# Decoder layer pair on one core: the last MoE expert worked batch by batch, the second self-attention begun on the first batch, and its output projection in f16 parts

**Profiler page.** How to read it: one execution, slowest core, us unless ns; L and a number is a source line. 1 busy time by engine, 2 the same in 40 slices (tenths; PEclk the granted TensorE clock), 3 DMA queues, 4 the chain that set the end, 5 groups by cost and what they waited for, 6 DMA issues and landing times.

```text
span 509.1 us, 12379 instructions
## 1 busy us (share of the span) xinstructions
PE 454.2 (89%) x4396; PEld 318.5 (63%) x4396; DVE 372.3 (73%) x1005; ACT 287.0 (56%) x618; POOL 122.3 (24%) x203
## 2 busy tenths in 40 slices
PE   3779878887787998599999999999999999999897
PEld 1234556666663766347676676677676767888756
DVE  3757858998767799677767778686777777447666
ACT  3752325564346796377767667676776766313460
POOL 5050000270014467102322243132311211111200
PEclk9979879998987999699999999999999999998999
DMA  7298914500000130100100000000000000000001
GB/s 214 59 98 98 101 14 140 181 4 1 0 2 23 41 103 1 32 1 1 32 4 1 1 15 15 0 0 0 0 0 0 1 1 3 1 2 1 1 0 42
DMA packets 15616, 15.74 MB, mean 31 GB/s; under 512 B 1348, under 2 KB 12859, under 8 KB 15579
## 3 DMA queue, kind: packets, MB, share of 16 engines
q1 hardware_dynamic: 15579, 15.24, 14.5%
HBM read 10.52 MB, written 4.72 MB: 30 GB/s over the span
## 4 chain that ended last, share of the span: by engine, by line
PE 71%; DVE 20%; ACT 4%; issue 3%; DMA 1%; DVEq 0%; SPq 0%; ACTq 0%
PE bank L865 16%; PE bank L1308 11%; PE bank L1261 9%; PE bank L1197 5%; PE bank L1302 5%; PE bank L1161 3%; PE bank L1148 3%; PE bank L1211 3%; PE bank L1193 2%; DVE PX L1608 2%; DVE mx L1606 2%; PE bank L974 1%; PE bank L1420 1%; PE bank L870 1%; DVE stats L1447 1%
## 5 line engine op out<-in xcount | busy, mean ns | idle before, releaser
L779 ACT ACTIVATE SN<-SN,nmx 128x512 f32<-128x512 f32 x128 | 92.9, 726 | 9.4 <-DVE nmx L1808 8.4
L528 POOL TENSOR_TENSOR CTX<-YT 128x128 f32 (+1 forms) x64 | 29.4, 459 | 197.2 <-DVE YT L1806 197.2
L865 PE MATMUL bank<-cs,SN 128*128 128x128 f32 x512 | 67.5, 274 | 1.6
L865 PEld LDWEIGHTS bank<-cs,SN 128*128 128x128 f32 x512 | 57.0, 141 | 17.2 <-issue 11.5
L1261 PE MATMUL bank<-TK,TQ 64*128 64x512 f16 x384 | 52.6, 380 | 0.0
L1793 DVE CUSTOM_DVE_ANT_0 SN<-bank,strip 128x512 f32<-128x512 f32 x64 | 43.3, 677 | 1.3 <-PE bank L1261 1.3
L1808 DVE CUSTOM_DVE_ANT_0 SN<-bank,strip 128x512 f32<-128x512 f32 x64 | 43.6, 682 | 0.0
L1801 DVE COPY PTO<-bank 128x512 f32<-128x512 f32 x32 | 22.1, 692 | 23.8 <-PE bank L1308 23.8
L1801 DVE COPY Z<-bank 128x512 f32<-128x512 f32 x32 | 22.1, 692 | 23.4 <-PE bank L1308 23.3
L787 ACT COPY PTO<-bank 128x512 f32<-128x512 f32 x32 | 18.8, 586 | 29.5 <-PE bank L1308 29.5
L787 ACT COPY Z<-bank 128x512 f32<-128x512 f32 x32 | 18.8, 586 | 27.3 <-PE bank L1308 27.3
(11 more groups left out here) (300 smaller groups left out, 906.3 us busy)
## 6 DMA issues: line engine op xcount, KB each, us to landing
bias_rows<-biasr SPq DMA_DIRECT2D x1, 4096.0 KB, 44.4
band<-bias_rows SPq DMA_DIRECT2D x1, 3072.0 KB, 13.0
wqkv<-in_twqkv SPq DMA_DIRECT2D x8, 192.0 KB, 2.7
w1s<-in_w SPq DMA_DIRECT2D x8, 128.0 KB, 2.3
w2s<-in_w SPq DMA_DIRECT2D x8, 128.0 KB, 2.1
wB<-in_wb SPq DMA_DIRECT2D x1, 753.0 KB, 6.2
wA<-in_wa SPq DMA_DIRECT2D x1, 520.0 KB, 5.2
X<-in_x SPq DMA_DIRECT2D x2, 256.0 KB, 3.2
```

Of the source, the lines that this page charges most:

```text
L779: sc.activation(p, p, ACT.Exp, bias=nmx[:, r % RING, h:h + 1], scale=-1.0, accum_out=psm[:, r % RING, h:h + 1]).then_inc(sm["exp_ready"], 1)
L865: return nc.tensor.transpose(out_, in_, ident[0:n, 0:n])
```

**Timings so far.**

- time, median of 3 runs: 510.97 us
- profiled execution: its own time / its span: 511.17 us / 509.1 us
- busy: PE, VectorE, ScalarE, GpSimd: 454.2, 372.3, 287.0, 122.3 us
- granted TensorE clock, mean: 0.956
- 300 to 400 us (attention, steady): PE, VectorE, ScalarE, GpSimd busy: 99.52, 76.38, 70.72, 27.06 us of 100
- VectorE: gated sum of one batch; normalised rows of one batch: 1.05 us; 1.01 us
- VectorE: low part of 128x512 of the hidden layer; of a projection: 846 ns; 692 ns
- ScalarE: high part of a projection (128x512): 584 ns
- GpSimd: context block, one product of 128x128 f32: 459 ns, 64 times

**Reference program.**

```python
# end of layer 0: 8 experts, top 2 of them weigh in
h_mid = gelu(einsum('th,ehf->etf', ln2_out, moe_w1))        # 128 -> 256
expert_out = einsum('etf,efh->eth', h_mid, moe_w2)          # 256 -> 128
x = x + hidden_after_attn + einsum('eth,et->th', expert_out, weights)
...
# start of layer 1: 16 heads of 64, on layernorm(x)
q, k, v = (shape(y @ w) for w in (wq, wk, wv))
scores = einsum('bhqd,bhkd->bhqk', q, k) + position_bias
out = einsum('bhqk,bhkd->bhqd', softmax(scores), v).reshape(b, s, 1024)
x = x + out @ wo
```

**Patch.**

- Expert 7 is split by batch: on TensorE the order is hidden 7 (batch 0), output 6 (0), hidden 7 (1), output 7 (0), a transpose of weights, 14 filler matmuls, output 6 (1), the transposes of the first batch's normalised rows, output 7 (1). The filler is new here.
- The projections are ordered by batch (q, k, v of batch 0, then of batch 1). The attention's first step follows q and k of batch 0; the norm, the transposes and the projections of batch 1 stand inside steps 0 to 3.
- The jobs of the next head pair move from steps 1 to 6 of each eight to steps 5, 6, 7, 9, 10 and 11, counted from the start of the pair before.
- GpSimd splits the output weight once, and makes each context block by three operations (product, f16 high part, f16 low part) in place of one. `out_tile` does 24 f16 matmuls in place of 8 f32 ones.

```diff
@@ -63,12 +63,14 @@
 ALL_BANK = 7
 HID_BANK = (2, 3, 5, 6)
 CHUNKS = ((0, 1), (1, 1), (2, 2), (4, 2), (6, 2))
-PROJECTIONS = [("q", 0), ("k", 0), ("q", 1), ("k", 1), ("v", 0), ("v", 1)]
+PROJECTIONS = [("q", 0), ("k", 0), ("v", 0), ("q", 1), ("k", 1), ("v", 1)]
 JOBS = len(PROJECTIONS)
 SPLIT_JOBS = 4
+LOW_OF = {0: 0, 1: 1, 3: 2, 4: 3}
 JOB_BANK = 7
-FIRST_BANKS = (6, 7, 4, 5, 6, 7)
-JOBS_FROM = 1
+FIRST_BANKS = (5, 3, 6, 7, 6, 7)
+YP_BANK = (4, 4)
+LAST_ORDER = (0, 2, 1, 3)
 STRIP = 2 * S - P
...
@@ -264,7 +266,9 @@
             rps = t5("rps", [P, RING, 2])
             PTO = t5("PTO", [P, 2, S])
             PTE = Z[:, :, :].rearrange("p (h t) c -> p h (t c)", h=2)
-            CTX = t5("CTX", [P, PAIRS, TOK])
+            CTX = t5("CTX", [P, PAIRS, 2, TOK], F16)
+            CTW = t5("CTW", [P, P])
+            WOP = t5("WOP", [P, 2, PAIRS * P], F16)
             RAW = YT[:, :].rearrange("p (r c) -> p r c", c=2 * P)
             WO = XB
...
@@ -511,9 +511,17 @@
                     pool.wait_ge(sm["tw_split"], (i * 2 + u) * 2 + 1)
                     gp.tensor_tensor(WP[u][:, 1, :], w, WP[u][:, 0, :], ALU.subtract).then_inc(sm["tw_split"], 1)
+            pool.wait_ge(sm["ld_band"], 16)
             for u in range(2):
                 for part in range(2):
                     split_part(0, u, part)
+                for part in range(6):
+                    strip_part(u, u, part)
+            wo = WO[:, :, :].rearrange("p n c -> p (n c)")
+            pool.wait_ge(sm["ld_wo"], 16)
+            gp.tensor_tensor(WOP[:, 0, :], wo, ones[:, 0:1].to_broadcast([P, PAIRS * P]), ALU.mult).then_inc(sm["ow_ready"], 1)
+            pool.wait_ge(sm["ow_ready"], 2)
+            gp.tensor_tensor(WOP[:, 1, :], wo, WOP[:, 0, :], ALU.subtract).then_inc(sm["ow_ready"], 1)
             pool.sem_inc(sm["ctt_ready"], RING)
             def t5_step(i, n, s, last):
@@ -523,12 +531,17 @@
                     u, b, qt = where(r)
                     raw = RAW[:, r % RING, :]
                     c = P * (TG * b + qt)
-                    dst = CTX[:, bass.ds(i * 2 + r // ROWS, 1), c:c + P].rearrange("p o c -> p (o c)")
+                    dst = CTX[:, bass.ds(i * 2 + r // ROWS, 1), :, c:c + P].rearrange("p o k c -> p (o k) c")
+                    pool.wait_ge(sm["ctt_ready"], RING + n - 5)
                     pool.wait_ge(sm["raw_ready"], n - 4)
-                    gp.tensor_tensor(dst, raw[:, 0:P], raw[:, P:2 * P], ALU.mult).then_inc(sm["ctt_ready"], 1)
+                    gp.tensor_tensor(CTW[:, :], raw[:, 0:P], raw[:, P:2 * P], ALU.mult).then_inc(sm["ctw_ready"], 1)
+                    pool.wait_ge(sm["ctw_ready"], 2 * n - 9)
+                    gp.tensor_tensor(dst[:, 0, :], CTW[:, :], ones[:, 0:1].to_broadcast([P, P]), ALU.mult).then_inc(sm["ctw_ready"], 1)
+                    pool.wait_ge(sm["ctw_ready"], 2 * n - 8)
+                    gp.tensor_tensor(dst[:, 1, :], CTW[:, :], dst[:, 0, :], ALU.subtract).then_inc(sm["ctt_ready"], 1)
                 for u in range(2):
-                    part = s - (LAG + 2 * u)
+                    part = s - LAG * (u + 1)
                     if part in (0, 1) and not last:
                         if part == 0:
...
-                        act.wait_ge(sm["gel_ready"], n + j + 1 + 4)
-                        fb, half = j // 2, j % 2
-                        sc.copy(HID[u][:, 0, fb, S * half:S * half + S], HF[:, j, :]).then_inc(sm["hid_hi"], 1)
-
-                    for j in range(4):
-                        act.wait_ge(sm["hid_mm"], n + j + 1)
-                        act.wait_ge(sm["hid_lo"], n + j + 1)
-                        sc.activation(HF[:, j, :], bank[(0, 1, 3, 4)[j]][:, :], ACT.Gelu_apprx_tanh).then_inc(sm["gel_ready"], 1)
-                        if j >= 1:
-                            high(j - 1)
-                    high(3)
+                    hidden_high(i * 2 + u, u)
+            hidden_high(NE - 2, 0)
+            act.wait_ge(sm["eo_mm"], (NE - 1) * 2 - 2 + 4)
+            for half in range(2):
+                for p in (2 * half, 2 * half + 1):
+                    gelu(NE - 1, p, LAST_ORDER[p])
+                for p in (2 * half, 2 * half + 1):
+                    high(NE - 1, 1, p, LAST_ORDER[p])
             act.preload_act_table_set("natural_log_exp_and_others")
             act.wait_ge(sm["wqt_mm"], 1)
-            sc.copy(WIN[:, :], bank[2][:, :]).then_inc(sm["win_ready"], 1)
-            for g in range(NG):
-                rstd_of(5, g)
...
@@ -1168,19 +1204,56 @@
                 for u in range(2):
                     hidden(i * 2 + u + 1, 1 - u)
                     expert_out(i * 2 + u, u)
-            hidden(NE - 1, 1)
-            for u in range(2):
-                expert_out(NE - 2 + u, u)
+            def last_hidden(half):
+                e = NE - 1
+                pe.wait_ge(sm["w1_split"], e * 2 + 2)
+                for fb in range(2):
+                    j = 2 * fb + half
+                    pe.wait_ge(sm["gel_ready"], e * 4 + j + 1)
+                    for k, (x_part, w_part) in enumerate(PRODUCTS):
+                        ins = mm(bank[(0, 1, 3, 4)[j]][:, :], w1p[1][:, w_part, P * fb:P * fb + P],
+                                 YM[:, x_part, S * half:S * half + S], start=(k == 0), stop=(k == 2))
+                    ins.then_inc(sm["hid_mm"], 1)
+
+            def half_out(e, u, half, b):
+
+                pe.wait_ge(sm["w2_split"], e * 2 + 2)
+                for t in range(TG):
+                    for k, (h_part, w_part) in enumerate(PRODUCTS):
+                        for fb in range(2):
+                            ins = mm(bank[b][:, P * t:P * t + P], HID[u][:, h_part, fb, S * half + P * t:S * half + P * t + P],
+                                     w2p[u][:, w_part, P * fb:P * fb + P], start=(k == 0 and fb == 0), stop=(k == 2 and fb == 1))
+                ins.then_inc(sm["eo_mm"], 1)
+
+            last_hidden(0)
+            pe.wait_ge(sm["hid_lo"], (NE - 2) * 4 + 4 + 4)
+            pe.wait_ge(sm["acc_ready"], 2 * NE - 3)
+            half_out(NE - 2, 0, 0, 5)
+            last_hidden(1)
+            pe.wait_ge(sm["hid_lo"], (NE - 1) * 4 + 2 + 4)
+            half_out(NE - 1, 1, 0, 2)
             pe.wait_ge(sm["wq_ready"], 4)
+            pe.wait_ge(sm["gel_ready"], (NE - 1) * 4 + 3 + 4)
             for j in range(FB):
-                ins = tr(bank[2][:, P * j:P * j + P], WQ[:, P * j:P * j + P])
+                ins = tr(bank[1][:, P * j:P * j + P], WQ[:, P * j:P * j + P])
             ins.then_inc(sm["wqt_mm"], 1)
-
-
-            norm_t(5, 4, Y)
-            pe.wait_ge(sm["ln_yt"], 10)
+            keep_busy(0, 14)
+            pe.wait_ge(sm["acc_ready"], 2 * NE)
+            half_out(NE - 2, 0, 1, 6)
+
+            def projected_norm(g):
+                pe.wait_ge(sm["ln_y"], nth_norm(5, g))
+                for t in range(TG):
+                    ins = tr(bank[YP_BANK[g]][:, P * t:P * t + P], Y[:, TG * g + t, :])
+                ins.then_inc(sm["ln_tp"], 1)
+
+            pe.wait_ge(sm["gel_ready"], NE * 4 + 4)
+            projected_norm(0)
+            pe.wait_ge(sm["hid_lo"], NE * 4 + 4)
+            half_out(NE - 1, 1, 1, 7)
+            pe.wait_ge(sm["ln_yt"], 9)
             def project(j, u, b=JOB_BANK):
...
                 else:
                     pe.wait_ge(sm["to_ready"], max(tile - 1, 1))
                 for p in range(PAIRS):
-                    ins = mm(bank[out_bank(tile)][:, 0:P], CTX[:, p, P * tile:P * tile + P], WO[:, p, :], start=(p == 0), stop=(p == PAIRS - 1))
+                    for k, (c_part, w_part) in enumerate(PRODUCTS):
+                        ins = mm(bank[out_bank(tile)][:, 0:P], CTX[:, p, c_part, P * tile:P * tile + P], WOP[:, w_part, P * p:P * p + P],
+                                 start=(p == 0 and k == 0), stop=(p == PAIRS - 1 and k == 2))
...
@@ -1254,7 +1339,8 @@
                         pe.wait_ge(sm["pj_ready"], (i * 2 + s // ROWS) * SPLIT_JOBS + 2 * b + 2)
                     if s >= 2:
                         pe.wait_ge(sm["ttr_ready"], (n - 1) * 2)
-                    pe.wait_ge(sm["ln_yt"], 10)
+                    if s == 0:
+                        pe.wait_ge(sm["win_ready"], 1)
                     for k, (q_part, k_part) in enumerate(PRODUCTS):
                         for h in range(2):
                             r = slice(TD * h, TD * h + TD)
@@ -1263,10 +1349,7 @@
                             if k == 2:
                                 ins.then_inc(sm["ts_mm"], 1)
                     if s == 0:
-
-                        for j in range(SPLIT_JOBS, JOBS):
-                            pe.wait_ge(sm["pj_ready"], j - SPLIT_JOBS + 1)
-                            project(j, 0, FIRST_BANKS[j])
+                        project(2, 0, FIRST_BANKS[2])
                 job = t5_job(s, last)
                 if job:
                     j, u, ahead = job
@@ -1274,27 +1357,29 @@
                     if j == 0:
```

(238 more changed lines are left out.)

**Effect.** The edit hardly moved the run time (-0.42%).

The changed kernel takes 508.04 us (median of 20 runs, 506.51 to 509.76), the kernel before, timed beside it, 509.99 us (20 runs). The ratio is 0.9958, with a 95% interval of 0.9943 to 0.9973: faster, by about 2 us, where 6.2 had been forecast. The profiled execution took 507.95 us, with a span of 506.1 us and a mean clock of 0.966.

A forecast was written before the change was run, and what follows sets the result against it. TensorE bounds attention and output tiles; between experts and attention it waits for VectorE and ScalarE. Hand-over (5.2 - 2.4, about 2.8 us) plus output tiles (3.4 us) sum to 6.2 us, thus 504.8 us, range 500.8 to 509.2.

The forecast's parts named there:

- First scores near 211.5 us: Hand-over from experts to attention: with the new order the first scores start near 211.5 us instead of 218.14.
- The clock: TensorE from 205 to 215 us: before the change its clock falls to 0.50; twelve projection matmuls take 5.17 us.
- the way to the slower side: TensorE's gaps keep its clock at 0.50 until step 4, output tiles wait about 0.7 us: 513 us; slower, chance 0.06.
- The jobs that are owed: Attention by step 4: three jobs of 0.79 us for the next pair still owed, costing 2.4 us of the hand-over's 5.2.
- batch 1's work inside steps 2 to 4: Attention start: batch 1's norm, split and projections hold up these steps; step 4's scores near 222.7 us instead of 227.90.
- The output tiles: TensorE-bound tail: 24 f16 matmuls take about 1.43 us instead of 1.98, saving 0.55 a tile, 3.4 us in all.
- GpSimd's three operations: Context blocks in attention: about 1.4 us a step, inside a step of over 3 us and a ring of four blocks.

**Why the prediction was wrong.**

The forecast was 504.8 us, a gain of 6.2; measured were 508.04 against 509.99 us, ratio 0.9958 (0.9943 to 0.9973). The direction was right, and the time lies in the stated range, but the gain is a third of the forecast.

**The main cause** is that GpSimd's two new splits of the output weight (1.89 and 2.58 us) run while VectorE makes the normalised rows of batch 0 and the last two low parts of the hidden layer (the f16 remainders; of batch 1, whose output TensorE does before the first projections), and VectorE stands still for them. Four row instructions took 3.06 us and two low parts 3.20; with the splits held back until after the hand-over from the experts to the attention, and nothing else changed, they took 1.48 and 1.28, the first scores came 5.0 us earlier after expert 5's output, and the kernel took 502.36 us in place of 508.04.

**First scores near 211.5 us.** The prediction walked through the new order with the durations of the table of the kernel before and had the first scores 6.6 us earlier; they came at 215.72, which is 2.45 us earlier counted from expert 5's output. This is the step that failed: GpSimd's splits of the output weight stand in no term of it. It priced GpSimd only for the three operations of an attention step, by whether GpSimd itself had the time, and not by what VectorE loses beside it. The trace before had a hint: the hidden low part took 846 ns on average, the low part of a projection, of the same size but read from PSUM, 692. The walk itself was sound: without the splits beside it the stretch from expert 5's output to the scores is 19.55 us, 7.4 below the 26.99 of before.

The Trainium skill, page "SBUF — State Buffer", section "Who interferes with whom", says that GpSimd shares an SBUF port pair with VectorE as an exclusive lock held for a whole instruction, and that `tensor_scalar`, where it enters a mode that uses both ports, and instructions with two SBUF inputs, beside a GpSimd instruction that reads SBUF, can be on the losing side. The same section of the Trainium skill says that an instruction with at most one SBUF input outside the two-port modes is not. The traces agree with both: 1.94 us for a row instruction (`tensor_scalar`) beside the 1.89 us split, 2.60 us for a low part with two SBUF inputs beside the 2.58 us split, and 0.68 us, as without it, for the attention's instructions beside a 2.15 us split. That GpSimd's splits cause the loss is shown by moving them; that it is the port pair rests on this agreement, and no run here tells it from another cause of the same pattern.

**The clock.** The prediction let the clock come back with the new order, and named its staying low only as the way to the slower side. TensorE did stand from 205 to 210 us (1.04 us busy of 5), and the granted clock then averaged 0.66 over 5 us, between its lower level of 0.50 and full speed. With filler matmuls in the two waits, the waits for VectorE stayed and 1.6 us came back. This is a share of the 5.0 us and no loss beside it: with the splits held back the clock stayed at 1.00 from 195 to 240 us without more filler.

**The jobs that are owed.** A job is one projection for the next head pair; the new order does it some steps later. The prediction charged three jobs at 0.79 us, 2.4 us, and batch 1's work inside steps 2 to 4 at about 1.4 us more. Up to step 5, by which four jobs are owed, the change costs 0.58 us, and from there to the first output tile 1.90 us without the new wait below. That is four jobs at about 0.48 us: a step with a job takes 3.62 to 3.65 us and one without 3.14. In a step without a job eight transposes of TensorE take 1.06 us in place of 0.87 and begin 0.08 us late, so a job of 0.75 us takes the place of 0.27 us that TensorE otherwise loses; what holds the transposes there no view names. The term was 3.8 us and measured 2.5.

**The wait that was not seen.** The last projection job now comes at step 11 of a 16-step body, where it came at step 6, but VectorE still prepares the similarity weights at step 10 of the last body, behind a wait for the last projection. VectorE sat 2.41 us and TensorE 1.57; moving that preparation two steps on shortened the stretch by 1.77 us in the trace. The prediction charged the moved jobs as TensorE's work and did not look for the waits that count projections. By the timed runs alone this share is not resolved (with this move alone the kernel took 508.00 us).

**The output tiles.** Predicted were 0.55 us a tile and 3.4 us in all, from the experts' f16 matmuls of the same shape. A tile takes 1.45 us instead of 1.98, and the stretch from the first tile to the similarity is 24.7 us in the changed kernel and its four variants, instead of 28.2: 3.5 us. This term was right. GpSimd's three operations did not matter; one tile waited 0.16 us for them.

Together: -6.2 as forecast, +4.2 for the first scores, -1.4 for jobs and batch 1, +1.8 for the unseen wait, -0.1 for the tiles, gives -1.7; the timed runs have -2.0. That the jobs were priced too high and the wait not at all nearly cancels, by luck. With the splits held back and the preparation moved, the kernel took 501.85 us beside 510.18 before: the change is then worth 8.3 us, more than was forecast.

**What to carry to other kernels.**

Work that goes to an engine with time to spare must be checked against what its neighbour does at that moment. Here GpSimd's long instructions cost VectorE 3.5 us beside instructions that read SBUF, and nothing beside the attention's, which read PSUM and at most one SBUF tensor. Such a stand-still shows as a long duration and not as a wait, so compare one instruction's longest with its median (1.94 and 0.34 us). When jobs move to later steps, list every wait on their semaphore, on all engines, and move the readers too. Price work that is put off by what the later step becomes longer (0.48 us here), not by the work's own duration (0.75 to 0.79 us).

**What the runs showed of the hardware.**

A VectorE instruction of 0.34 us (its median) took 1.94 us beside one GpSimd instruction of 1.89 us and ended 0.08 us behind it, whereas short GpSimd copies of 0.40 to 0.50 us cost the four row instructions only 0.4 us in all (1.48 us with the splits held back, against 1.12 for the other batch's four, with GpSimd idle). In these runs the length of GpSimd's single instruction went with what VectorE lost at a time. A low part that began 0.07 us before the second split kept its 0.68 us; the split took 2.58 us there and 2.15 beside the attention, so the loss may fall on GpSimd too, which no run tried apart.
